# A graph network's edge lists, matrix clearing and top-k routing on one core: three changes at the head and the tail

## The diff under test

The clearing of A waits for the edge lists; VectorE's constants are made ahead of the keys. The search takes the ordered weight as two 16-bit halves in f32, with four rounds each. The placing products take f16 operands, and the node number is split into a multiple of 128 and a lane, in two halves of `is_c` that are added afterwards. GpSimd no longer scales and splits the feed-forward weights: ScalarE makes the high half and VectorE the low half, after the indices. Semaphores and tiles follow suit.

```diff
 # GpSimd
-            nc.gpsimd.iota(nid, pattern=[[P, NT]], base=0, channel_multiplier=1, ...)
+            nc.gpsimd.iota(lane, pattern=[[0, 1]], base=0, channel_multiplier=1, ...)
+            nc.gpsimd.iota(nid, pattern=[[P, NT]], base=0, channel_multiplier=0, ...)
...
-            pool.wait_ge(ffn_in, 96)
-            for w, raw in ffn_weights:
-                nc.gpsimd.tensor_scalar(raw, raw, WS, None, ALU.mult).then_inc(w_scaled, 1)
-            for i, (w, raw) in enumerate(ffn_weights):
-                pool.wait_ge(w_hi, i + 1)
-                nc.gpsimd.tensor_tensor(flat(w[:, 1]), raw, flat(w[:, 0]), ALU.subtract).then_inc(w_lo, 1)
             pool.wait_ge(idx_ready, 1)
 # ScalarE
             act.wait_ge(zero_made, 1)
+            act.wait_ge(edges_in, 32)
             with act.Fori(0, NT) as t:
                 act.dma_start(A_tiles[:, t, 0:NP], zero_rows).then_inc(a_zeroed, 16)
...
-            for i, (w, raw) in enumerate(ffn_weights):
-                act.wait_ge(w_scaled, i + 1)
-                nc.scalar.copy(flat(w[:, 0]), raw).then_inc(w_hi, 1)
+            act.wait_ge(ffn_in, 96)
+            for w, raw in ffn_weights:
+                nc.scalar.activation(flat(w[:, 0]), raw, ACT.Copy, scale=WS).then_inc(w_hi, 1)
 # VectorE, head
-            dve.wait_ge(edges_in, 32)
-            link(nc.vector.tensor_scalar(src_in[0:EP, :], src_in[0:EP, :], CB, KEY_BASE, ...))
-            link(nc.vector.tensor_tensor(I(keys[0][0:EP, 0:EC]), dst_in[0:EP, :], src_in[0:EP, :], ALU.bitwise_or))
             dve.wait_ge(consts, 5)
...
             link(nc.vector.tensor_tensor(spare, spare, tmp, ALU.bitwise_or))
+            dve.wait_ge(edges_in, 32)
+            link(nc.vector.tensor_scalar(src_in[0:EP, :], src_in[0:EP, :], CB, KEY_BASE, ...))
+            link(nc.vector.tensor_tensor(I(keys[0][0:EP, 0:EC]), dst_in[0:EP, :], src_in[0:EP, :], ALU.bitwise_or))
 # VectorE, search
-            for b in range(32 - DIGIT, -1, -DIGIT):
-                link(nc.vector.tensor_scalar(cand, ladder, b, None, ALU.logical_shift_left))
-                link(nc.vector.tensor_tensor(cand, cand, u_t.to_broadcast([P, CN]), ALU.bitwise_or))
-                as_float(cand, CN, cand)
-                link(nc.vector.tensor_tensor(h3, w3, cand.bitcast(f32)..., ALU.is_ge))
-                link(nc.vector.reduce_sum(part, h3, AX))
-                summed()
-                link(nc.vector.tensor_scalar(met, bank(5)[:, 0:CN], TOPK - 0.5, None, ALU.is_ge, ALU.add, accum_out=digit_f))
-                link(nc.vector.tensor_copy(digit, digit_f))
-                link(nc.vector.tensor_scalar(digit, digit, b, None, ALU.logical_shift_left))
-                link(nc.vector.tensor_tensor(u_t, u_t, digit, ALU.bitwise_or))
-            as_float(u_t, 1, thr_i)
+            def search(values, found, step):
+                v3 = values.unsqueeze(1).to_broadcast([P, CN, NT])
+                for b in range(16 - DIGIT, -1, -DIGIT):
+                    link(nc.vector.scalar_tensor_tensor(cand, ladder, step * (1 << b), found.to_broadcast([P, CN]), ALU.mult, ALU.add))
+                    link(nc.vector.tensor_tensor(h3, v3, cand..., ALU.is_ge))
+                    link(nc.vector.reduce_sum(part, h3, AX))
+                    summed()
+                    link(nc.vector.tensor_scalar(met, bank(5)[:, 0:CN], TOPK - 0.5, None, ALU.is_ge, ALU.add, accum_out=digit_f))
+                    link(nc.vector.scalar_tensor_tensor(found, digit_f, step * (1 << b), found, ALU.mult, ALU.add))
+            ... # two memsets and six operations of 49 columns make key_hi and key_lo
+            search(key_hi, upper, 1.0)
+            link(nc.vector.scalar_tensor_tensor(key_lo, key_hi, upper, key_lo, ALU.subtract, ALU.add))
+            search(key_lo, lower, LOW)
 # VectorE, placing
-            link(nc.vector.tensor_tensor(is_c, chunks..., at_c..., ALU.is_equal))
-            link(nc.vector.tensor_tensor(is_c, is_c, nid..., ALU.mult))
+            link(nc.vector.tensor_tensor(in_c, chunks..., at_c..., ALU.is_equal))
+            link(nc.vector.tensor_tensor(is_c[:, :, 0, :], in_c, nid..., ALU.mult))
+            link(nc.vector.tensor_scalar(is_c[:, :, 1, :], in_c, lane, None, ALU.mult))
...
-            nc.vector.tensor_tensor(idx, bank(7)[:, 0:CHUNKS], pads, ALU.add).then_inc(idx_ready, 1)
+            link(nc.vector.tensor_tensor(pads, bank(7)[:, 0:CHUNKS], pads, ALU.add))
+            nc.vector.tensor_tensor(idx, bank(7)[:, CHUNKS:2 * CHUNKS], pads, ALU.add).then_inc(idx_ready, 1)
+            dve.wait_ge(ffn_in, 96)
+            for i, (w, raw) in enumerate(ffn_weights):
+                dve.wait_ge(w_hi, i + 1)
+                nc.vector.scalar_tensor_tensor(flat(w[:, 1]), raw, WS, flat(w[:, 0]), ALU.mult, ALU.subtract).then_inc(w_lo, 1)
 # TensorE, placing (is_p and is_c are f16 now); its wait for w_lo moves behind the first transposes
-                    last = nc.tensor.matmul(bank(7)[:, 0:CHUNKS], is_p[i % 2][:, t, :], is_c[:, i * TG + t, :],
+                    last = nc.tensor.matmul(bank(7)[:, 0:2 * CHUNKS], is_p[i % 2][:, t, :], is_c[:, i * TG + t]...,
```

More of the change, by code:

```diff
@@ L255, in build @@
         CN = (1 << DIGIT) - 1
-        u_t, digit, thr_i = c(1, i32), c(1, i32), c(1, i32)
-        ladder, cand, t1 = c(CN, i32), c(CN, i32), c(CN, i32)
+        upper, lower = c(1), c(1)
+        ladder, cand = c(CN), c(CN)
+        key_i, part_i, key_hi, key_lo = c(NT, i32), c(NT, i32), c(NT), c(NT)
         hits, part, met = c(CN * NT), c(CN), c(CN)
@@ L265, in build @@
         pads = c(CHUNKS)
-        is_p = c(TG * P).rearrange("p (t r) -> p t r", t=TG), c(TG * P).rearrange("p (t r) -> p t r", t=TG)
-        is_c = c(NT * CHUNKS).rearrange("p (t r) -> p t r", t=NT)
+        is_p = [c(TG * P // 2, f16).rearrange("p (t r) -> p t r", t=TG) for _ in range(2)]
+        in_c = c(NT * CHUNKS, f16)[:, 0:NT * CHUNKS].rearrange("p (t r) -> p t r", t=NT)
+        is_c = c(NT * CHUNKS, f16).rearrange("p (t s r) -> p t s r", t=NT, s=2)
+        lane = c(1)
         idx = c(CHUNKS, i32)
@@ L293, in build @@
         env_split, gw_eye, gw_hi, gw_lo = sem("env_split"), sem("gw_eye"), sem("gw_hi"), sem("gw_lo")
-        w_scaled, w_hi, w_lo = sem("w_scaled"), sem("w_hi"), sem("w_lo")
+        w_hi, w_lo = sem("w_hi"), sem("w_lo")
         below_ready, below_summed, bound_ready = sem("below_ready"), sem("below_summed"), sem("bound_ready")
@@ L570, in _ @@
             pool.wait_ge(w_done, 2 * NT)
-            nc.gpsimd.iota(nid, pattern=[[P, NT]], base=0, channel_multiplier=1,
+            nc.gpsimd.iota(lane, pattern=[[0, 1]], base=0, channel_multiplier=1,
+                           allow_small_or_imprecise_dtypes=True).then_inc(list_consts, 1)
+            nc.gpsimd.iota(nid, pattern=[[P, NT]], base=0, channel_multiplier=0,
                            allow_small_or_imprecise_dtypes=True).then_inc(list_consts, 1)
@@ L576, in _ @@
                            allow_small_or_imprecise_dtypes=True).then_inc(list_consts, 1)
-            nc.gpsimd.iota(ladder, pattern=[[1, CN]], base=1, channel_multiplier=0).then_inc(list_consts, 1)
+            nc.gpsimd.iota(ladder, pattern=[[1, CN]], base=1, channel_multiplier=0,
+                           allow_small_or_imprecise_dtypes=True).then_inc(list_consts, 1)
             nc.gpsimd.iota(pads, pattern=[[P, CHUNKS]], base=NP - TOPK, channel_multiplier=1,
                            allow_small_or_imprecise_dtypes=True).then_inc(list_consts, 1)
-            pool.wait_ge(list_consts, 5)
+            pool.wait_ge(list_consts, 6)
             nc.gpsimd.affine_select(out=pads, in_=pads, compare_op=ALU.is_ge, fill=0.0, base=-TOPK,
@@ L870, in _ @@
             link(nc.vector.memset(zeros_row, 0.0))
-            dve.wait_ge(edges_in, 32)
-            link(nc.vector.tensor_scalar(src_in[0:EP, :], src_in[0:EP, :], CB, KEY_BASE, ALU.logical_shift_left, ALU.bitwise_or))
-            link(nc.vector.tensor_tensor(I(keys[0][0:EP, 0:EC]), dst_in[0:EP, :], src_in[0:EP, :], ALU.bitwise_or))
             dve.wait_ge(consts, 5)
@@ L887, in _ @@
             link(nc.vector.tensor_tensor(spare, spare, tmp, ALU.bitwise_or))
+            dve.wait_ge(edges_in, 32)
+            link(nc.vector.tensor_scalar(src_in[0:EP, :], src_in[0:EP, :], CB, KEY_BASE, ALU.logical_shift_left, ALU.bitwise_or))
+            link(nc.vector.tensor_tensor(I(keys[0][0:EP, 0:EC]), dst_in[0:EP, :], src_in[0:EP, :], ALU.bitwise_or))
             a = [0]
@@ L1274, in _ @@
             dve.wait_ge(wcol_cut, 1)
-            dve.wait_ge(list_consts, 6)
-            link(nc.vector.memset(u_t, 0))
+            dve.wait_ge(list_consts, 7)
             asked = [0]
[L1279 to L1283, removed]
             def summed():
@@ L1289, in summed @@
                 dve.wait_ge(counted, asked[0])
-            w3 = wcol[:].unsqueeze(1).to_broadcast([P, CN, NT])
             h3 = hits.rearrange("p (c t) -> p c t", c=CN)
-            for b in range(32 - DIGIT, -1, -DIGIT):
```

(49 more changed lines are left out.)

## What the kernel has to compute

```python
xn = _layernorm(x)                       # x: 6250 x 256, src/dst: 206250 edges
x = x + gnn(xn, stack([src, dst]), ...) + mix(xn, ...)
x = x + ffn(_layernorm(x), ...)

# gnn, two layers: mean over the neighbours, then four experts, softmax weighted
agg = segment_sum(z[col], row, N) / maximum(count, 1)
z = relu(einsum(weights, einsum(concat([agg, z]), W[l]) + z))

# ffn: only the routed nodes go through it
weights = x @ wr + br                    # one number for each node
_, idx = top_k(weights, k)               # k = 3125, the first 3124 are kept
sel = x[idx[:k-1]]
y = (gelu(sel @ w1 + b1) @ w2 + b2) * weights[idx]
processed = zeros_like(x).at[idx].set(y)
return processed + x
```

## Baseline

| | |
|---|---|
| median of 3 runs | 3383.01 us (3379.87 to 3383.35) |
| the profiled execution: its own time, its span | 3386.24 us, 3383.9 us |
| busy share of the span: PE, DVE, POOL, ACT | 66%, 60%, 50%, 10% |
| chain of waits, by engine: POOL, DVE, issue, PE | 46%, 20%, 17%, 14% |
| clearing of A, ScalarE's queue | 49 DMAs, 1568 KB each |
| sort, search, placing | to 508 us; 3130.9 to 3182.3 us; to 3215.5 us |
| feed-forward part, from the indices to the end | 3215.5 to 3383.9 us |

### One profiled run, no edit

The page is one execution under the profiler, slowest core; times in us unless marked ns, Lnnn a source line. Parts: engine busy times, 40 slices in busy tenths (PEclk is TensorE's granted clock), DMA queues, the critical chain, the costliest instruction groups (busy, mean ns, idle before and its releaser), DMA issues.

```text
span 3383.9 us, 32655 instructions
## 1 busy us (share of the span) xinstructions
PE 2225.2 (66%) x11465; PEld 1209.6 (36%) x11465; DVE 2032.9 (60%) x2865; ACT 327.4 (10%) x598; POOL 1681.2 (50%) x1718
## 2 busy tenths in 40 slices
PE   0011111888767878654759874978997699978388
PEld 0011110444543434322324432434443344433366
DVE  6988887555448586652624434171526546786665
ACT  0000000444200101001000000000010010000032
POOL 0000004777777777777777777777777100000253
PEclk9975555999878888877879987989998899989599
DMA  9920002211453122020342323243332345543021
GB/s 402 426 125 0 0 0 75 55 46 34 128 185 96 40 67 78 0 67 11 96 125 64 112 59 115 59 126 104 111 114 58 123 133 175 172 155 124 18 70 48
DMA packets 316128, 338.17 MB, mean 100 GB/s; under 512 B 64769, under 2 KB 302593, under 8 KB 308962
## 3 DMA queue, kind: packets, MB, share of 16 engines
q1 hardware_dynamic: 242660, 234.82, 22.4%
q10 hardware_dynamic: 18158, 91.36, 6.6%
q0 software_dynamic: 55184, 10.35, 2.1%
HBM read 215.64 MB, written 120.73 MB: 99 GB/s over the span
## 4 chain that ended last, share of the span: by engine, by line
POOL 46%; DVE 20%; issue 17%; PE 14%; DMA 2%; ACT 1%; DVEq 0%; POOLq 0%; SPq 0%; ACTq 0%
POOL A L553 46%; DVE arena L898 6%; DVE arena L900 6%; PE ps L1499 5%; PE ps L1557 3%; DVE acc L1134 2%; PE ps L1679 2%; PE ps L1396 2%; PE ps L1668 2%; DVE mean L1151 1%; DMA arena<-in_dst 1%; PE ps L1647 1%; DMA A<-cnt,addr 0%; DVE aggT L1186 0%; DVE zs L1243 0%
## 5 line engine op out<-in xcount | busy, mean ns | idle before, releaser
L553 POOL DMA_INDIRECT A<-cnt,addr x1612 | 1577.6, 979 | 1052.1 <-DVE cnt L976 537.4
L1499 PE MATMUL ps<-arena,zs 128*128 128x448 f16 x2744 | 540.4, 360 | 228.5 <-DMA arena<-A 228.5
L1151 DVE TENSOR_REDUCE mean<-arena 128x448 f32<-128x3136 f16 x84 | 462.4, 5505 | 2.9
L1499 PEld LDWEIGHTS ps<-arena,zs 128*128 128x128 f16 x2744 | 272.1, 100 | 491.6 <-issue 196.6
L1396 PE MATMUL ps<-ident,arena 128*128 128x128 f32 x256 | 58.0, 420 | 441.0 <-DVEq L940 364.9
L1522 PE MATMUL ps<-arena 128*128 128x448 f16 x1680 | 318.9, 352 | 0.0
L1557 PE MATMUL ps<-gws,aggT 128*128 128x512 f16 x1176 | 272.9, 387 | 33.1 <-DVE acc L1134 31.8
L1151 DVE TENSOR_REDUCE inv<-arena 128x448 f32<-128x3136 f16 x14 | 77.4, 5529 | 310.7 <-DMA arena<-A 309.7
L571 POOL IOTA arena<- 128x49 f32 x1 | 0.2, 182 | 481.1 <-PE ps L1557 481.1
L1134 DVE SCALAR_TENSOR_TENSOR acc<-ps,wts,acc 128x256 f32<-128x256 f32 x441 | 213.3, 484 | 15.8
L1101 DVE SCALAR_TENSOR_TENSOR lg<-ps,envb_sb 128x28 f32<-128x28 f32 x14 | 2.6, 187 | 360.9 <-PE ps L1545 337.7
(11 more groups left out here) (241 smaller groups left out, 2235.1 us busy)
## 6 DMA issues: line engine op xcount, KB each, us to landing
arena<-A SPq DMA_DIRECT2D x196, 784.0 KB, 5.5
A<-zs ACTq DMA_DIRECT2D x49, 1568.0 KB, 32.5
A<-cnt,addr POOLq DMA_INDIRECT x1612, 2.1
arena<-in_x SPq DMA_DIRECT2D x49, 128.0 KB, 2.3
xTd<-arena SPq DMA_DIRECT2D x49, 128.0 KB, 1.7
accd<-acc ACTq DMA_DIRECT2D x49, 128.0 KB, 1.7
zs<-xpd SPq DMA_DIRECT2D x49, 128.0 KB, 2.1
addr<-accd SPq DMA_DIRECT2D x49, 128.0 KB, 2.2
```

Source lines behind the costliest of these rows:

```text
L553: nc.gpsimd.indirect_dma_start(A, bass.IndirectOffsetOnAxis(ap=addr[:, at:at + 1], axis=0), cnt16[:, at:at + 1], None).then_inc(arrived, 16)
L1151: nc.vector.reduce_sum(of_u, a_ring[:, u, :, :].rearrange("p c r -> p r c"), AX).then_inc(a_counted, 1)
L1499: last = nc.tensor.matmul(ps_agg[b][half][:, 0:HR], zs[:, ct, part_, half * P:(half + 1) * P], a_ring[:, u, cc, :], start=(ct == us[0] * T ...
```

## On the chip

Change in run time: -1.6%.

The changed kernel takes 3327.31 us (median of 4 runs, 3325.58 to 3327.87), against 3383.18 us for the kernel before beside it (3379.87 to 3384.91): 55.9 us less, a ratio of 0.9835 with a 95% interval of 0.9818 to 0.9852. The profiled execution took 3325.58 us and has a span of 3323.8 us.

What follows compares the result with a forecast made beforehand. The prediction took VectorE's sort at the head, the serial VectorE-TensorE search and TensorE's f32 placing products as the bounds: 21.8 + 23.3 + 11.8 - 0.9 = 56 us less, from 3383 to 3327 us, between 3319 and 3337.

Steps and rivals of the forecast that it cites:

- The search: Serial VectorE-TensorE threshold search near the end: 51.4 us falls to 28.1, eight rounds of 3.25 plus 2.1 set-up, 23.3 less.
- The placing: After the search, from first comparison to indices: 22.3 us falls to 10.5 as VectorE's f16 comparisons set the pace, 11.8 less.
- The head: Kernel start, up to VectorE's sort: the sort starts at 17.6 us instead of 39.37, 21.8 us less.
- The estimate of 10: At the head: with the matrix cleared later, the edge lists land by 10 us instead of 29.5.
- That the gain passes down to the end: From sort to end: the sort bounds all that follows, since the scatter starts only once its lists are ready; 21.8 us.
- 7.9, 0.9 and 1.5: Placing, in us: seven f16 comparisons of 1.1 each; a last group; the matrix's second half and an add.
- The weight subtractions behind the indices: After the placing: VectorE's two subtractions, about 2.3 us each, run beside the gathers; 0 to 1 us lost.
- the strongest way to slower: VectorE's f16 operations hold up GpSimd's gathers and scatter waits take the head's gain: only 3390 us; slower 0.01.
- The clock: TensorE's clock is 0.50 through the placing products anyway, so a quieter TensorE costs nothing before the feed-forward part.

## Looking back

### Why the prediction was right

The time came out as forecast because the four changed stretches lie on one serial path, and what each gained or lost went on to the end. The main cause, in two parts of about equal size: the sort starts 20.4 us earlier, 13.7 of them since the edge lists no longer share the DMA engines with the clearing of the matrix and 6.7 since VectorE's constants are made while it waits; and the search is 23.5 us shorter, 15.0 of them since GpSimd no longer works beside it. The placing gives 13.4, and 2.8 are lost behind the indices. That is 54.5 in the profiles, and 55.9 by the medians.

- The head: forecast as 21.8 us less, with the lists in by 10 us. It was 20.4. The step that was off is the lists' landing: 15.9 us, 1.31 us after the constants were done. With the clearing's wait for the lists alone taken out of the changed kernel they landed at 29.7, the sort started 13.7 us later and the kernel was 42.6 instead of 55.9 us below the kernel before, so the sharing is the cause of 13.7 of the 20.4. The estimate of 10 was given without a working. With the clearing held back the DMA engines were only 30% busy from 4 to 16 us and moved 123 GB/s, so the lists took longer although the engines had room. The Trainium skill, "DMA: Bandwidth & Descriptors", section "Why a DMA increments its semaphore by 16 and not by 1", says that a transfer uses the largest number of engines up to 16 that divides the slowest dimension on both of its sides. By that rule an estimate for 125 rows is 5 of 16, 31%, and the trace's share agrees, though it does not show which engines worked.
- That the gain passes down to the end: the sort's first operation and the first scatter are 503.3 us apart before and after, and the head's change alone took 22.4 us off the kernel (interval 17 to 28).
- The search: forecast as 23.3 less, measured 23.5. A round went from 4.47 to 3.26 us, against 3.25 forecast. Of the 23.5 us 15.0 were VectorE being held up in the kernel before: four operations took 5.41, 4.33, 2.72 and 3.99 us where 0.17, 0.93, 0.16 and 0.17 are usual. Two of them ran beside GpSimd's scaling of the weights (L593), which the forecast named, and two beside its subtractions (L596), which it did not, as the timeline of the kernel before shows:

```profile
3136.28 5.39 POOL L593 TENSOR_SCALAR zs<-zs 128x2048 f32<-128x2048 f32 x1 [5.45 <-DMA arena<-in_b]
3136.29 5.41 DVE L1283 TENSOR_SCALAR arena<-arena 128x15 int32<-128x15 int32 x1
3141.64 5.36 POOL L593 TENSOR_SCALAR arena<-arena 128x2048 f32<-128x2048 f32 x1
...
3141.74 4.33 DVE L1297 TENSOR_TENSOR arena<-wcol,arena 128x735 f32<-128x735 f32 x1
...
3146.99 4.07 POOL L596 TENSOR_TENSOR arena<-zs,arena 128x2048 f16<-128x2048 f32 x1
...
3148.36 2.72 DVE L1304 TENSOR_TENSOR arena<-arena 128x1 int32<-128x1 int32 x1
3151.02 4.05 POOL L596 TENSOR_TENSOR arena<-arena 128x2048 f16<-128x2048 f32 x1
3151.12 3.99 DVE L1294 TENSOR_SCALAR arena<-arena 128x15 int32<-128x15 int32 x1
```

The other 8.5 are the operations: the old search, run without GpSimd's work beside it, took 36.4 us against 27.9. With the weights put back on GpSimd the new search took 37.7 us and the kernel was 47.7 instead of 55.9 us below the kernel before. The Trainium skill, "SBUF — State Buffer", section "Who interferes with whom", says that an operation of VectorE and one of GpSimd that want the port pair they share exclude each other for a whole instruction. The traces agree in part: the held-up operations began beside GpSimd's, and five of the eight, in the kernel before and in the one with the weights back on GpSimd, lasted until GpSimd's instruction ended. But one in the former (the 4.33 us) ended 0.9 us before it and two in the latter 1.7 us, and shortly behind each of these two a comparison of 735 columns with two inputs in SBUF took its usual 0.93 and 0.92 us (the profile's spans of GpSimd are rough).

- The placing: forecast as 11.8 less, measured 13.4. The mechanism, VectorE setting the pace in f16, was right; two terms were too large. A comparison that writes f16 took 1.01 us and not 1.1, and the rest 1.7 (0.85 for the second half of the matrix, the last products and two additions) and not 2.6. The forecast's own terms, 7.9, 0.9 and 1.5, add up to 10.3 and not to the 10.5 that it used. With the operands of the products put back to f32 TensorE took 21.15 us again, the stretch from the first comparison to the indices 22.7 instead of 8.1, and the kernel was 39.3 instead of 55.9 us below the kernel before.
- The weight subtractions behind the indices: forecast to run beside the gathers for a loss of 0 to 1 us. They cost 2.8. The forecast compared VectorE's time with the gathers' and put nothing into the sum for VectorE holding up GpSimd, which it named only as the strongest way to slower. In the kernel before the copy of five indices and the first gather were:

```profile
3215.58 0.19 POOL L612 COPY arena<-arena 128x5 int32<-128x5 int32 x1 [60.51 <-DVE arena L1343]
3216.05 1.05 POOL L602 DMA_INDIRECT arena<-xn2d,arena  x1 [0.28 <-POOL arena L612]
```

In the changed kernel the copy took 2.07 us and the first gather 2.77. With the subtractions left out they took 0.19 and 1.01 again, and from the copy to the end it was 167.9 us instead of 171.1; the kernel was 59.3 instead of 55.9 us below the kernel before, a difference too small for the intervals to show, so the traces carry it.

- The clock: it was forecast that a quieter TensorE costs nothing. The granted clock was 0.50, the level of 1.2 GHz, through the placing and the gathers before and after. The feed-forward products began at 3225.5 and 3166.3 us, and the clock stood at 0.69 on average from 3228 to 3231 before and at 0.94 from 3169 to 3172 after. This point held.

So errors of both signs met: 1.4 too much for the head and 1.9 too little lost behind the indices, against 1.6 too little for the placing and 0.2 for the search. The forecast was 56, the stretches give 54.5 and the medians 55.9. The mechanisms were right; that the total is right to a fraction of a microsecond is luck.

### What to carry to other kernels

A load that the whole kernel waits for should have the DMA engines to itself: a bulk transfer with over 300 us to spare, started beside it, cost 13.7 us here. Work moved to an idle engine is not free if that engine shares something with the busy one; look for tiny operations that take microseconds, and ask the same question of the place where the work goes. When a gain or a loss of 8 us does not show at the end, compare the stretches in the trace before giving it up: another stretch may have moved. With the old search put back into the changed kernel the search took 8.5 us more, yet the kernel was 57.9 us below the kernel before and not less than 55.9, since its scatter was 11.0 us shorter.

### What the runs showed of the hardware

Two loads of 125 rows each kept the DMA engines 30% busy from 4 to 16 us and moved 123 GB/s; with the clearing started beside them the share was 95% and 387 GB/s in the same stretch. The pace of GpSimd's scatter differs between kernels with the same scatter code: the median issue is 971 ns in the kernel before, 967 after and 958 with the old search put back, and from the first of the 1,612 issues to the last it is 2091.4, 2088.0 and 2077.0 us; the cause is open. Differences of ten microseconds between variants of such a kernel need the trace.
